# The first part of a two-chain convolution scan in a new order, and its last chunk stored row by row

### Which function is being tuned?

```python
def step(carry, x_row):
    inp = x_row + carry
    out = relu(conv_row(inp) + bias[None, :, None])   # 9 taps, padding 4, 128 -> 128 channels
    return (out, out)
...
g = v.reshape(B_, 32, C_ // 32, H_, W_)
m = jnp.mean(g, axis=(2, 3, 4), keepdims=True)
s = jnp.var(g, axis=(2, 3, 4), keepdims=True)
gn = (g - m) / jnp.sqrt(s + 1e-5)
...
x = x + conv_rows(gn, kernel, bias)
```

### What does the change do?

The rows' tiles `xn` are cleared by GpSimd under a semaphore of their own. Chain 1's first group is split between ScalarE and VectorE as chain 0's is (even images on ScalarE), and the last two images of a chain are loaded with their halves in turns. The first images to be normalised are split evenly between ScalarE and VectorE. ScalarE reads one half of chain 1 before chain 0's root, and all of chain 1's halves and its root ahead of step 2. VectorE takes the last pieces in another order, and the stream-making for chain 0's third row is put between the small steps of chain 1, with TensorE's averages of chain 1 ahead of that row's products. The last chunk is stored as three rows, each when it is final.

```diff
-        FIRST_NORM = ((0, 1), (4, 5))
-        FIRST_NORM_1 = (0, 3)
+        FIRST_NORM = ((0, 2), (4, 6))
+        FIRST_NORM_1 = (0, 4)
...
+        FIRST_ORDER = list(range(2 * G - 4)) + [2 * G - 4, 2 * G - 2, 2 * G - 3, 2 * G - 1]
         for c in CHAINS:
-            for j in range(2 * G):
-                place_half(c, 0, j, (2 * G * c + j) % FIRST_SLOTS)
+            for i, j in enumerate(FIRST_ORDER):
+                place_half(c, 0, j, (2 * G * c + i) % FIRST_SLOTS)
...
-            return range(G) if g else range(c, G, 2)
+            return range(G) if g else range(0, G, 2)
...
-                for j in range(FIRST_SLOTS if c == 0 else 0, 2 * G - 2):
+                for j in FIRST_ORDER[FIRST_SLOTS if c == 0 else 0:-4]:
                     load_half(c, 0, j)
                 load(c, 0)
-                for j in range(2 * G - 2, 2 * G):
+                for j in FIRST_ORDER[-4:]:
                     load_half(c, 0, j)
...
-            store(1, ALL_CHUNKS - 1)
+            g, part = divmod(ALL_CHUNKS - 1, CHUNKS)
+            for r in range(R):
+                step = step_of(1, R * (ALL_CHUNKS - 1) + r)
+                for lane in LANES:
+                    if work(lane, step)[0] == 1:
+                        sp.wait_ge(row_final[lane], step + 1)
+                first = (part * R + r) * W
+                sp.dma_start(
+                    out_view[:, first_image(1, g):first_image(1, g) + G, first:first + W],
+                    x_row(1, R * (ALL_CHUNKS - 1) + r, 0, G),
+                ).then_inc(x_stored[1][(ALL_CHUNKS - 1) % XS], 16)
...
+            for c in CHAINS:
+                nc.gpsimd.memset(xn[c][:, :, :, :, :], 0.0).then_inc(rows_cleared, 1)
...
             def first_averages_1():
-                pe.wait_ge(one_taken[0], LEAD + 1)
+                pe.wait_ge(one_taken[1], LEAD)
...
             for step in range(STEPS):
-                middle_products(0, step)
                 if step == LEAD:
                     first_averages_1()
+                middle_products(0, step)
                 middle_products(1, step)
...
+            take_half(1, halves_1[0])
             roots(0, 0)
-            act.wait_ge(pads_cleared, 1)
+            act.wait_ge(rows_cleared, len(CHAINS))
...
-            for j in halves_1[0:2]:
-                take_half(1, j)
+            take_half(1, halves_1[1])
+            take_half(1, halves_1[2])
             take_one(0, 0)
             take_one(1, 0)
-            take_half(1, halves_1[2])
+            take_half(1, halves_1[3])
+            take_half(1, halves_1[4])
             positive_part(0, 0)
             positive_part(1, 0)
-            take_half(1, halves_1[3])
+            take_half(1, halves_1[5])
             take_one(0, 1)
             take_one(1, 1)
-            for j in halves_1[4:6]:
-                take_half(1, j)
+            take_half(1, halves_1[6])
+            take_half(1, halves_1[7])
             positive_part(0, 1)
             positive_part(1, 1)
+            roots(1, 0)
+            normalise(1, 0, *FIRST_NORM_1).then_inc(first_norm_ready, 1)
...
                 take_one(0, step)
-                if step == LEAD:
-                    for j in halves_1[6:]:
-                        take_half(1, j)
-                    roots(1, 0)
-                    normalise(1, 0, *FIRST_NORM_1).then_inc(first_norm_ready, 1)
...
-            for c in CHAINS:
-                last = clear(xn[c][:, :, :, :, :])
...
-            dve.wait_ge(pads_cleared, 1)
             pieced = [[b for b in range(G) if b not in summed(c, 0)] for c in CHAINS]
             for b in pieced[0]:
+                take_pieces(0, 2 * b)
                 if b == pieced[0][-1]:
-                    channel_stats(0, 0, end=False)
-                for half in range(2):
-                    take_pieces(0, 2 * b + half)
+                    put_together(0, pieced[0][:-1])
+                take_pieces(0, 2 * b + 1)
                 if b == pieced[0][0]:
                     make_weights()
-                if b == pieced[0][-2]:
-                    put_together(0, pieced[0][:-1])
+            channel_stats(0, 0, end=False)
             put_together(0, pieced[0][-1:]).then_inc(mean_in[0], 1)
...
-            take_pieces(1, 0, 0, 2)
+            halves_1 = [2 * b + half for b in pieced[1] for half in range(2)]
             group_variance(0, 0)
-            take_pieces(1, 0, 2, PIECES)
             variance_eps(0, 0)
-            take_pieces(1, 1, 0, 2)
+            take_pieces(1, halves_1[0], 0, 2)
             scale_and_shift(0, 0)
...
-            for half in range(2):
-                take_pieces(1, 2 * pieced[1][2] + half)
+            for j in halves_1[2:4]:
+                take_pieces(1, j)
             row_ends(1)
-            row_begins(0, LEAD)
-            for half in range(2):
-                take_pieces(1, 2 * pieced[1][3] + half)
-            put_together(1, pieced[1])
-            channel_stats(1, 0)
+            for j in halves_1[4:7]:
+                take_pieces(1, j)
+            put_together(1, pieced[1][:-1])
+            take_pieces(1, halves_1[7])
+
+
+            channel_stats(1, 0, end=False)
+            put_together(1, pieced[1][-1:]).then_inc(mean_in[1], 1)
+            input_row(0, LEAD)
             group_variance(1, 0)
+            first_streams(0, LEAD)
             variance_eps(1, 0)
+            last_streams(0, LEAD)
             scale_and_shift(1, 0)
```

More of the change, by code:

```diff
@@ L181, in conv_scan_kernel @@
         pads_cleared = sem("pads_cleared")
+        rows_cleared = sem("rows_cleared")
         weights_step = sem("weights_step")
@@ L364, in _ @@
                         load(c, k - 1 + XS)
-            store(1, ALL_CHUNKS - 1)
+            g, part = divmod(ALL_CHUNKS - 1, CHUNKS)
[9 more added lines that the diff above has]
+                ).then_inc(x_stored[1][(ALL_CHUNKS - 1) % XS], 16)
             for c in CHAINS:
                 for s in range(XS):
-                    sp.wait_ge(x_stored[c][s], 16 * len(range(s, ALL_CHUNKS, XS)))
+                    count = len(range(s, ALL_CHUNKS, XS))
+                    if c == 1 and s == (ALL_CHUNKS - 1) % XS:
+                        count += R - 1
+                    sp.wait_ge(x_stored[c][s], 16 * count)
         @block.gpsimd
@@ L615, in _ @@
             nc.scalar.activation(warm[:, 0:1], warm[:, 0:1], ACT.Sqrt)
+            halves_1 = [2 * b + half for b in summed(1, 0) for half in range(2)]
             for b in summed(0, 0):
@@ L625, in _ @@
             act.wait_ge(weights_loaded, 32)
-            halves_1 = [2 * b + half for b in summed(1, 0) for half in range(2)]
-            for j in halves_1[0:2]:
-                take_half(1, j)
+            take_half(1, halves_1[1])
+            take_half(1, halves_1[2])
             take_one(0, 0)
             take_one(1, 0)
-            take_half(1, halves_1[2])
+            take_half(1, halves_1[3])
+            take_half(1, halves_1[4])
             positive_part(0, 0)
             positive_part(1, 0)
-            take_half(1, halves_1[3])
+            take_half(1, halves_1[5])
             take_one(0, 1)
             take_one(1, 1)
-            for j in halves_1[4:6]:
-                take_half(1, j)
+            take_half(1, halves_1[6])
+            take_half(1, halves_1[7])
             positive_part(0, 1)
             positive_part(1, 1)
+            roots(1, 0)
+            normalise(1, 0, *FIRST_NORM_1).then_inc(first_norm_ready, 1)
             for step in range(LEAD, STEPS):
@@ L679, in _ @@
                 clear(z[lane][:, :])
-                clear(y_ps[lane][:, 0, :])
-            for c in CHAINS:
-                last = clear(xn[c][:, :, :, :, :])
+                last = clear(y_ps[lane][:, 0, :])
             last.then_inc(pads_cleared, 1)
@@ L797, in input_row, with first_streams @@
                 last.then_inc(q_ready[lane], 1)
-            def middle_streams(lane, step):
+            def first_streams(lane, step):
                 _, _, lo, hi = work(lane, step)
@@ L809, in middle_streams, with last_streams @@
                                         planes(lane, D[3], D[1], lo, hi), ALU.subtract).then_inc(f_ready[lane], 1)
+            def last_streams(lane, step):
+                _, _, lo, hi = work(lane, step)
+                at = slice(K * lo, K * hi)
+                shape = [C, 2, K * (hi - lo)]
                 dve.wait_ge(f_ready[lane], step + 1)
@@ L873, in row_begins @@
                 input_row(lane, step)
-                middle_streams(lane, step)
+                first_streams(lane, step)
+                last_streams(lane, step)
             def row_ends(step):
@@ L886, in row_ends @@
                     small_statistics(c, step)
-            dve.wait_ge(pads_cleared, 1)
             pieced = [[b for b in range(G) if b not in summed(c, 0)] for c in CHAINS]
             for b in pieced[0]:
+                take_pieces(0, 2 * b)
                 if b == pieced[0][-1]:
-                    channel_stats(0, 0, end=False)
```

(18 more changed lines are left out.)

### What does the profiler show before the change?

One profiled execution on the slowest core, in us unless ns is written; L12 is line 12 of the kernel. 1 busy time (PEld: TensorE's weight loads), 2 busy tenths in 40 slices (PEclk: granted clock), 3 DMA queues, 4 the chain that ended last, 5 costly groups with the idle time before them and its releaser, 6 DMA issues.

```text
span 2071.3 us, 28135 instructions
## 1 busy us (share of the span) xinstructions
PE 1989.3 (96%) x8806; PEld 1649.9 (80%) x8806; DVE 1857.4 (90%) x3452; ACT 1600.6 (77%) x2904; POOL 546.5 (26%) x299
## 2 busy tenths in 40 slices
PE   1589999999999999999999999999999999999998
PEld 0478888888888888888888888888888888888886
DVE  7789999999999999999999999999999999999997
ACT  6778999898888978887788889888656665666553
POOL 0012222222222222222222222222222222222222
PEclk7789999999999999999999999999999999999999
DMA  9946664667556535665466555566323423342322
GB/s 393 345 141 191 191 214 145 213 195 246 155 184 203 185 120 185 205 200 173 152 212 191 187 161 156 188 190 214 102 96 124 163 96 111 127 144 96 120 96 72
DMA packets 218547, 356.30 MB, mean 172 GB/s; under 512 B 5280, under 2 KB 201888, under 8 KB 218400
## 3 DMA queue, kind: packets, MB, share of 16 engines
q1 hardware_dynamic: 218400, 354.51, 52.0%
HBM read 236.52 MB, written 117.96 MB: 171 GB/s over the span
## 4 chain that ended last, share of the span: by engine, by line
PE 93%; DVE 3%; issue 1%; ACT 1%; DMA 1%; DVEq 0%; POOLq 0%; POOL 0%; SPq 0%; ACTq 0%
PE y_ps L402 55%; PE one_ps L402 19%; PE minus_ps L402 19%; DVE bn L692 1%; DMA xr<-in_x 1%; ACT unused L565 0%; ACT xn L517 0%; ACT unused L574 0%; DVE xn L675 0%; DVE z L795 0%; DVE e L805 0%; DVE z L675 0%; DVE y_ps L781 0%; DVE xn L868 0%; DVE part L767 0%
## 5 line engine op out<-in xcount | busy, mean ns | idle before, releaser
L392 POOL TENSOR_TENSOR xr<-positive,xr 128x800 f32<-128x800 f32 (+1 forms) x292 | 545.0, 1866 | 1518.6 <-DVE middle L811 1175.0
L402 PE MATMUL y_ps<-ends,w 128*128 128x264 f32 (+1 forms) x3504 | 798.7, 383 | 2.2 <-DVE ends L825 2.2
L517 ACT ACTIVATE xn<-xr,norm 128x102 f32<-128x102 f32 x1514 | 773.5, 585 | 3.4 <-DVE norm L754 3.4
L402 PEld LDWEIGHTS y_ps<-ends,w 128*128 128x128 f32 x3504 | 654.4, 189 | 122.6 <-issue 3.1
L402 PE MATMUL y_ps<-e,w 128*128 128x272 f32 (+1 forms) x1752 | 446.3, 391 | 14.5 <-issue 7.0
L402 PE MATMUL one_ps<-middle,w 128*128 128x272 f32 (+1 forms) x1752 | 447.5, 391 | 4.1 <-ACT plus_one L529 4.1
L402 PE MATMUL minus_ps<-middle,w 128*128 128x272 f32 (+1 forms) x1752 | 444.9, 390 | 2.8 <-DVE part L767 2.8
L402 PEld LDWEIGHTS y_ps<-e,w 128*128 128x128 f32 x1752 | 328.3, 190 | 85.7 <-DVE e L805 10.6
L795 DVE SCALAR_TENSOR_TENSOR z<-y_ps,xn 128x864 f32<-128x864 f32 (+1 forms) x284 | 296.6, 1044 | 107.3 <-PE y_ps L402 103.4
L542 ACT ACTIVATE positive<-y_ps 128x272 f32<-128x272 f32 (+1 forms) x292 | 155.7, 533 | 303.5 <-DVE z L795 287.9
L402 PEld LDWEIGHTS one_ps<-middle,w 128*128 128x128 f32 x1752 | 329.3, 190 | 75.1 <-issue 4.5
(11 more groups left out here) (65 smaller groups left out, 700.2 us busy)
## 6 DMA issues: line engine op xcount, KB each, us to landing
xr<-in_x SPq DMA_DIRECT2D x96, 1200.0 KB, 8.8
out<-xr SPq DMA_DIRECT2D x96, 1200.0 KB, 6.5
stat_in<-in_x SPq DMA_DIRECT2D x116, 900.0 KB, 5.6
xr<-in_x SPq DMA_DIRECT2D x12, 900.0 KB, 11.6
xr<-in_taps SPq DMA_DIRECT2D x1, 576.0 KB, 15.2
bias_col<-in_bias SPq DMA_DIRECT2D x1, 0.5 KB, 15.7
```

What stands on the lines that cost most here:

```text
L392: nc.gpsimd.tensor_tensor(x_row(c, n, lo, hi), positive[lane][:, lo:hi, :], x_row(c, n, lo, hi), ALU.add).then_inc(row_final[lane], 1)
L402: return nc.tensor.matmul(bank, weight, moving, start=start, stop=stop, skip_group_check=True)
L517: last = nc.scalar.activation(rows_n, rows, ACT.Identity, scale=norm[c][:, g % 2, 0, b:b + 1], bias=norm[c][:, g % 2, 1, b:b + 1])
```

### What were the times without the change?

| what | value |
|---|---|
| device time, median of 3 runs | 2072.28 us (2072.09 to 2073.17) |
| time of the profiled execution | 2073.1 us |
| its span | 2071.3 us |
| TensorE busy in the span | 1989.3 us (96%) |
| VectorE busy | 1857.4 us (90%) |
| ScalarE busy | 1600.6 us (77%) |
| GpSimd busy | 546.5 us (26%) |
| chain that ended last, share of TensorE | 93% |
| granted TensorE clock, mean | 0.985 |

### Faster or slower?

The kernel needs nearly the same time, 0.43% less.

The changed kernel takes 2063.93 us (median of 6 runs, 2063.45 to 2064.77) against 2072.44 us (6 runs, 2072.09 to 2075.2): ratio 0.9957, 95% interval 0.9944 to 0.997.

What follows compares the result with a forecast made beforehand. With TensorE busy without a gap in the steady stretch, only start and tail could move the end: 5.2 us at the start plus 1.4 us at the tail, 6.6 us, giving 2065.7 us, between 2060.5 and 2070.5 us.

Steps and rivals of the forecast that it cites:

- Row 0 about 3 us earlier: At the start, on chain 0: earlier last aggregate, shorter small steps and less normalising on VectorE start row 0 about 3 us earlier.
- The last aggregate: End of chain 0's statistics: GpSimd clearing the rows lets VectorE read earlier, but loads set the stage, so only 1 us.
- The small steps: Chain 0, after its statistics: with most pieces taken out of these steps, about 0.6 us goes.
- the normalising (1.3 us less): Chain 0's first rows: VectorE normalises 8 operations instead of 12, at 3.88/12 us each, 1.3 us less.
- Chain 1's statistics about 6.5 us earlier, by ScalarE's reading ahead: Chain 1: ScalarE reads partly in idle time, VectorE's 4.61 us wait goes, and the means come about 6.5 us earlier.
- About 2.7 us given back by the third row between the small steps and by four images on ScalarE: After chain 1's statistics: the third row on VectorE costs about 2 us, four images on ScalarE end 0.7 us later.
- the third row's term: Chain 1's small steps: chain 0's third row now runs on VectorE between them, giving back about 2 us.
- The third row's products at half speed, chain 1's at full; the wait for ScalarE's normalised row to end 5.2 us earlier: TensorE: third row's products run slow (3.06 against 1.62 us), chain 1's fast; the wait ending at 120.76 us ends 5.2 us earlier.
- TensorE carries that to the end: Steady stretch: TensorE is busy without a gap, so the 5.2 us won at the start reach the end.
- The tail 1.4 us shorter: Last store: a third of it, in shorter pieces, lands in about 3.6 us instead of 5.0 us, 1.4 us less.

### Why was the prediction right on the time and wrong on the source?

The main cause of the 8.5 us is the new place of chain 0's third row, between the small steps of chain 1's statistics. With only that put back, the changed kernel took 2070.26 us instead of 2063.93 us. It acts in two ways. VectorE no longer makes that row's streams ahead of its last pieces of chain 1, so chain 1's statistics are complete 37.7 us after row 0 begins, not 42.1 us as with the row put back (42.7 us in the kernel before). And the slow products of a TensorE that has idled are now the third row's, which nothing waited for, and no longer chain 1's first ones (1.64 us for the first set instead of 3.06 us). Keeping TensorE busy with idle products, in the kernel before, took it from 2072.77 us to 2068.32 us with no other change; in the changed kernel with the row put back it gave 2.8 us (2067.46 us instead of 2070.26 us).

Point by point:

- *Row 0 about 3 us earlier.* This step failed: it began 0.56 us later. The last aggregate was said to end 1 us earlier and ended 1.27 us later (48.39 us against 47.12 us). Over all traces it lies between 46.60 and 48.01 us in the three kernels with the old start and between 47.15 and 48.39 us in the five with the new one, so the 1.27 us are in part scatter, but no gain is to be seen. VectorE read its first pieces at 10.30 us instead of 17.32 us, yet the loads moved 403 GB/s from 10 to 40 us (409 GB/s before); VectorE's last half landed at 45.07 us, with its reading and the channel sums still to follow. The clearing on GpSimd was not timed by itself. The small steps were to give 0.6 us; they took 5.54 us instead of 5.01 us, since VectorE waited for a load of chain 1 (to 51.66 us) before the scale. With those pieces moved behind it the kernel took 2062.54 us instead of 2063.93 us. Only the normalising (1.3 us less) held: 2.66 us from scale to row 0 instead of 3.90 us.
- *Chain 1's statistics about 6.5 us earlier, by ScalarE's reading ahead.* They came 4.44 us earlier, all of it behind row 0 (5.0 us there, where the forecast left 3.5 us), and the source was misplaced. ScalarE's wait did vanish and VectorE did end last, as said. But with ScalarE reading ahead and the third row in its old place, the way from row 0 to the statistics was 42.1 us, hardly less than before. VectorE had 16 pieces left behind the third row's streams then, where the kernel before had 8. The prediction named the third row's move only as a cost; its gain here, 4.4 us, is what made the statistics early.
- *About 2.7 us given back by the third row between the small steps and by four images on ScalarE.* Mis-sized: from the statistics to chain 1's first products it took 10.74 us instead of 8.98 us, 1.76 us given back. The miss is the third row's term: the small steps with it took 4.70 us instead of 3.66 us, 1.0 us more and not 2; ScalarE's four images cost 0.76 us, about as said (4.13 us from the scale to chain 1's first row instead of 3.37 us).
- *The third row's products at half speed, chain 1's at full; the wait for ScalarE's normalised row to end 5.2 us earlier.* This held: 3.09 us for the third row's first set, 1.64 us for chain 1's (3.06 us before), and the row came 5.35 us earlier.
- *TensorE carries that to the end.* It did, with 1.7 us on top that the sum lacked: before, the clock fell a second time, for 3.4 us in which TensorE worked without a gap, soon after an idle gap of 2.21 us.
- *The tail 1.4 us shorter.* 1.26 us in the traces, 4.22 us after GpSimd's last row instead of 5.48 us; timed by itself the store gave 2071.72 us against 2072.77 us, which is not clear of noise.

The forecast of 2065.7 us was met within 1.8 us because the failed term (3 us at row 0) and the missing ones (the third row's move off VectorE's path, the second stretch of half clock) stood on opposite sides of the sum; that they nearly cancelled is luck.

### What carries over to other kernels?

When two chains wait on each other, ask of every piece of work ahead of the last statistic whether anything needs it before; work that nothing waits for belongs into the gaps of the small steps behind it. Put such work first on a TensorE that has idled, so that it, and not the critical products, pays the half clock. And before filling a gap with reading, see whether its load has landed: a filler that waits holds up all that stands behind it in the same queue (two such pieces cost 1.4 us here). When a filler is moved to a later place, count what it then stands in front of: here eight pieces of reading came to lie behind the third row's streams.

### What did the runs show of the hardware?

In the kernel before and with the third row put back, the half clock came twice: about 10 us after it had ended under chain 1's first products it returned, for 3.4 and 3.2 us. Both times TensorE had just gone back to work from a short idle gap, in brackets here (first the kernel before, then the third row put back):

```profile
122.67 1.72 PE L402 MATMUL y_ps<-e,w 128*128 128x272 f32 x6 [2.21 <-DVE e L805]
```

```profile
120.84 3.04 PE L421 MATMUL y_ps<-e,w 128*128 128x272 f32 x6 [2.46 <-DVE e L822]
```

The changed kernel and the two kernels whose idle time before chain 1's first products was filled have a gap in the same place, of 1.84, 1.83 and 2.08 us, and their clock stayed full from there to the tail (1.00 from 107 to 2060 us). Whether the second fall comes of the longer idle time before chain 1's first products or of the gap itself, no run parts.

The row-wise pieces, 400 bytes each, moved slower than those of 1200 bytes: about 260 GB/s at the end of the changed kernel against about 360 GB/s before. The Trainium skill, "DMA: Bandwidth & Descriptors", Specifications, gives 512 B as the least transfer for line rate; the trace agrees in direction. A third of the bytes landed in 3.6 us instead of 5.0 us, not in a third of the time. The slower rate is the smaller part of that: by these rates the bytes took, by estimate, 1.6 us of the 3.6 us (1.1 us at the faster rate) and 3.4 us of the 5.0 us; what is left, 2.0 and 1.6 us, did not shrink.
